# A cross-partition maximum on PE instead of POOL, and second-layer weights loaded once, in place

## The diff under test

`w2` is loaded once, each block u into the place where the halves of block u + 2 will stand, so a block's high half may be written only when block u - 2 has been split. The staging blocks, now five, serve `w1` alone. The maximum over partitions is made by a multiplication that spreads a column over a 128 x 128 tile of ones, a PE transpose into the bank `psF[0]`, and a DVE reduction. The first `up` waits for that reduction. All the tables of beats are replaced by others (not shown: only numbers, and the order of the same items).

```diff
-SLOTS = 6
+SLOTS = 5
+SPARE = 2
@@ tables
-PAIR_AT = [0.09, 76.36, 141.33, ...]
+PAIR_AT = [-29.29, 101.28, 186.66, ...]
@@ buffers
-        w2h, w2l = sb("w2h", [P, NU, N], F16), sb("w2l", [P, NU, N], F16)
+        w2s = sb("w2s", [P, NU + SPARE, 2, N], F16)
+        spread = sb("spread", [P, P], F32)
+        s_w2in = [sem(f"w2in{u}") for u in range(NU)]
+        def w2_raw(u):
+            return w2s[:, u + SPARE, :, :].rearrange("p h n -> p (h n)").bitcast(F32)
+        def w2_split(eng, u):
+            eng.wait_ge(s_w2lp if u in POOL_LOW else s_w2lo, low_count(u))
@@ sync
-            wloads = [(w1, u) for u in range(NU)] + [(w2, u) for u in range(NU)] * 2
             def load_weights(n):
-                if n < len(wloads):
-                    src, u = wloads[n]
+                u = n % NU
+                if n < NU:
                     if n >= SLOTS:
-                        wait_weights(eng, n - SLOTS)
-                    eng.dma_start(stage[:, n % SLOTS, :], src[u]).then_inc(s_w[n % SLOTS], 16)
+                        w1_split(eng, n - SLOTS)
+                    eng.dma_start(stage[:, n % SLOTS, :], w1[u]).then_inc(s_w[n % SLOTS], 16)
+                elif n < 2 * NU:
+                    eng.dma_start(w2_raw(u), w2[u]).then_inc(s_w2in[u], 16)
@@ gpsimd
-            def w2_all():
-                eng.wait_ge(s_gc, 2)
-                eng.partition_all_reduce(gmax[:, 1:2], gmax[:, 0:1], P, RMAX).then_inc(s_gall, 1)
-                eng.wait_ge(s_gall, 1)
@@ scalar
             def w2_high(u):
-                n = 2 * NU + u
-                eng.wait_ge(s_w[n % SLOTS], 16 * (n // SLOTS + 1))
-                eng.wait_ge(s_gc, 7)
-                act(w2h[:, u, :], stage[:, n % SLOTS, :], ACT.Copy, scale=w2scale[:, u:u + 1]).then_inc(s_w2hi, 1)
+                eng.wait_ge(s_w2in[u], 16)
+                eng.wait_ge(s_gc, 9)
+                if u >= SPARE:
+                    w2_split(eng, u - SPARE)
+                act(w2s[:, u, 0, :], w2_raw(u), ACT.Copy, scale=w2scale[:, u:u + 1]).then_inc(s_w2hi, 1)
@@ vector, w2_largest and w2_scale
+                eng.tensor_scalar(spread[:, :], spread[:, :], gmax[:, 0:1], None, ALU.mult).then_inc(s_gc, 1)
...
                 eng.wait_ge(s_gall, 1)
+                eng.tensor_reduce(gmax[:, 1:2], psF[0][:, 0:P], AX_X, ALU.max).then_inc(s_gc, 1)
@@ tensor
+            def w2_all():
+                eng.wait_ge(s_gc, 3)
+                eng.transpose(psF[0][:, 0:P], spread[:, :], idf[:, :]).then_inc(s_gall, 1)
...
+                    if t == 0 and u == 0:
+                        eng.wait_ge(s_gc, 4)
```

More of the change, by code:

```diff
@@ L42 @@
 RES = 6
[L45 to L114, removed]
-             (63.35, "weigh_high"), (63.67, "weigh_low"), (63.69, "recip_in"), (68.79, "normed"),
-             (70.94, "residual"), (72.66, "res_stats"), (74.04, "res_sum"), (78.8, "res_power"), (91.45, "y"),
-             (94.17, "y_high"), (97.77, "y_low"), (101.23, "turn_x2"), (104.19, "rank"), (111.89, "rank_high"),
-             (113.62, "rank_low"), (115.19, "mask", 0), (115.47, "pick", 0), (116.16, "mask", 1),
-             (122.35, "pick", 1), (124.17, "mask", 2), (127.18, "pick", 2), (127.99, "mask", 3),
-             (153.4, "pick", 3), (178.63, "turn_mask")]
@@ new lines @@
+PAIR_FIRST = [(-315.35, "power"), (-269.71, "stats"), (-263.97, "xn"), (-252.19, "xn_high"), (-247.7, "ctx_high"),
+              (-234.73, "xn_low"), (-231.07, "proj_q"), (-230.29, "stats_sum"), (-229.99, "ctx_low"),
+              (-180.83, "q_high"), (-178.13, "proj_k"), (-148.15, "k_high"), (-148.08, "q_low"),
+              (-144.11, "proj_v"), (-141.42, "k_low"), (-137.27, "v_scale"), (-103.48, "energy", 0),
+              (-103.29, "v_high"), (-98.43, "energy_max", 0), (-94.44, "v_low"), (-93.64, "energy", 1),
+              (-92.95, "energy_exp", 0), (-87.51, "energy_max", 1), (-86.83, "energy", 2),
+              (-85.97, "energy_max", 2), (-82.27, "p_high", 0), (-66.69, "energy_exp", 1), (-54.37, "energy", 3),
+              (-53.91, "p_high", 1), (-52.59, "p_low", 0), (-51.4, "energy_exp", 2), (-47.75, "turn_high", 0),
+              (-36.58, "p_low", 1), (-34.26, "z_ctx"), (-29.52, "turn_low", 0), (-28.35, "turn_v"),
+              (-27.63, "turn_low", 1), (-27.55, "turn_high", 1), (-17.71, "energy_max", 3), (-16.57, "p_high", 2),
+              (-13.09, "p_low", 2), (-11.17, "turn_high", 2), (-8.82, "energy_exp", 3), (-8.53, "p_high", 3),
+              (3.73, "turn_high", 3), (4.21, "turn_low", 2), (5.47, "p_low", 3), (11.82, "turn_low", 3),
+              (14.89, "recip"), (19.29, "weigh_high"), (19.34, "recip_out"), (22.59, "load"), (36.22, "recip_in"),
+              (36.95, "z_add"), (47.89, "weigh_low"), (48.66, "normed"), (59.28, "residual"), (60.81, "res_power"),
+              (60.91, "y"), (64.35, "y_high"), (68.77, "res_stats"), (73.51, "y_low"), (74.56, "res_sum"),
+              (88.24, "turn_x2"), (89.87, "rank"), (124.38, "rank_high"), (127.59, "rank_low"),
+              (143.92, "mask", 0), (146.6, "pick", 0), (154.85, "mask", 1), (160.12, "pick", 1),
+              (179.44, "mask", 2), (183.69, "pick", 2), (189.64, "mask", 3), (215.63, "pick", 3),
+              (229.62, "turn_mask")]
@@ new lines @@
+PAIR_SECOND = [(-178.89, "ctx_high"), (-167.63, "power"), (-158.17, "stats"), (-155.71, "ctx_low"),
+               (-134.72, "xn"), (-133.73, "proj_k"), (-131.63, "xn_high"), (-131.36, "xn_low"),
+               (-130.91, "stats_sum"), (-124.03, "proj_q"), (-114.17, "q_high"), (-108.76, "k_high"),
+               (-102.83, "q_low"), (-100.64, "load"), (-99.96, "k_low"), (-99.89, "proj_v"), (-99.62, "v_scale"),
+               (-97.27, "energy", 0), (-83.44, "v_high"), (-82.36, "v_low"), (-80.69, "energy_max", 0),
+               (-76.96, "energy_exp", 0), (-72.27, "p_high", 0), (-65.68, "turn_v"), (-62.17, "energy", 1),
+               (-51.96, "energy", 2), (-50.61, "energy_max", 1), (-49.44, "p_low", 0), (-44.58, "z_ctx"),
+               (-44.11, "turn_high", 0), (-40.9, "energy_max", 2), (-40.61, "energy_exp", 1),
+               (-34.16, "energy", 3), (-30.52, "p_high", 1), (-21.35, "turn_low", 0), (-17.52, "energy_exp", 2),
+               (-16.6, "turn_high", 1), (-15.74, "p_low", 1), (-13.18, "p_high", 2), (-11.01, "turn_high", 2),
+               (-10.45, "energy_max", 3), (-8.64, "energy_exp", 3), (-7.46, "z_add"), (13.01, "recip"),
+               (16.8, "turn_low", 1), (17.83, "p_high", 3), (21.15, "p_low", 2), (25.64, "recip_out"),
+               (26.22, "turn_high", 3), (39.52, "turn_low", 2), (41.91, "p_low", 3), (49.75, "turn_low", 3),
+               (50.25, "weigh_high"), (54.22, "recip_in"), (65.84, "weigh_low"), (66.21, "normed"),
+               (76.4, "residual"), (79.75, "res_stats"), (80.47, "res_power"), (80.65, "res_sum"), (85.86, "y"),
+               (86.37, "y_high"), (91.76, "y_low"), (94.1, "turn_x2"), (95.21, "rank"), (104.38, "rank_high"),
+               (112.38, "rank_low"), (112.6, "mask", 0), (120.08, "pick", 0), (121.46, "mask", 1),
+               (129.23, "pick", 1), (129.59, "mask", 2), (133.3, "pick", 2), (138.43, "mask", 3),
+               (142.74, "pick", 3), (150.28, "turn_mask")]
@@ new lines @@
+PAIR_ITEMS = [(-153.14, "load"), (-110.23, "ctx_high"), (-94.54, "stats"), (-90.87, "stats_sum"),
+              (-82.38, "power"), (-71.9, "ctx_low"), (-55.77, "xn"), (-51.65, "proj_k"), (-48.82, "xn_high"),
+              (-41.55, "xn_low"), (-40.94, "k_high"), (-39.26, "proj_q"), (-35.03, "q_high"), (-34.52, "k_low"),
+              (-29.64, "q_low"), (-29.29, "z_ctx"), (-26.59, "proj_v"), (-22.69, "v_scale"), (-16.5, "v_high"),
+              (-14.38, "energy", 0), (-14.29, "v_low"), (-6.78, "turn_v"), (-6.36, "energy_max", 0),
+              (-4.83, "energy_exp", 0), (-2.74, "energy", 1), (-0.65, "energy_max", 1), (4.96, "energy", 2),
+              (5.31, "p_high", 0), (6.65, "energy_exp", 1), (11.48, "p_low", 0), (11.56, "energy_max", 2),
+              (14.39, "energy", 3), (15.24, "p_high", 1), (16.76, "turn_high", 0), (19.82, "turn_low", 0),
+              (20.11, "p_low", 1), (20.29, "energy_exp", 2), (22.56, "turn_high", 1), (23.06, "p_high", 2),
+              (23.49, "energy_max", 3), (24.9, "z_add"), (32.87, "energy_exp", 3), (35.44, "turn_low", 1),
+              (39.04, "p_low", 2), (39.47, "p_high", 3), (39.82, "recip"), (46.64, "p_low", 3),
+              (47.84, "turn_high", 2), (50.18, "turn_high", 3), (54.88, "recip_out"), (55.17, "weigh_high"),
+              (56.43, "turn_low", 2), (59.3, "turn_low", 3), (61.87, "weigh_low"), (61.96, "recip_in"),
+              (65.88, "normed"), (71.82, "residual"), (72.01, "res_stats"), (74.38, "res_sum"),
+              (79.74, "res_power"), (80.68, "y_high"), (81.87, "y"), (84.02, "y_low"), (92.71, "turn_x2"),
+              (101.94, "rank"), (109.56, "rank_high"), (112.29, "rank_low"), (112.85, "mask", 0),
+              (120.84, "pick", 0), (123.53, "mask", 1), (130.63, "pick", 1), (137.23, "mask", 2),
```

(107 more changed lines are left out.)

56 lines of the change are left out of this document (removed), and 107 rows, old and new, of tables (TILE_FIRST, TILE_ITEMS, TILE_LAST, WEIGHT_ITEMS).

## The computation

```python
# attention, N = 512 positions, C = 64 channels, per batch element; Q = layernorm(x), K = V = ctx
q = Wq @ Q + bq;  k = Wk @ ctx + bk;  v = Wv @ ctx + bv
attention = softmax(q.T @ k)                      # 512 x 512
x = x + tanh(g_xattn) * (gamma * (v @ attention.T) + ctx)
# feed-forward over the last axis (512), per row of layernorm(x)
inter = xf @ c1_w.T @ c2_w.T                      # rank 16, 1792 wide
idx = argmax(inter.reshape(-1, 56, 32), axis=-1)  # one unit in each block of 32
h = relu(w1[idx] . xf);  out = sum(h * w2t[idx])
x = x + tanh(g_ffn) * out
```

## Where the time went without the edit

| what | value |
|---|---|
| median of 3 runs | 560.06 us (559.32 to 561.68) |
| the profiled execution's own time | 560.13 us |
| its span in the profile | 558.0 us |
| PE busy | 474.6 us (85%) |
| DVE busy | 424.8 us (76%) |
| ACT busy | 336.4 us (60%) |
| POOL busy | 183.6 us (33%) |
| loads into `stage` | 42 of 256 KB, 3.2 us to landing |

### One profiled run, no edit

The page is one execution under the profiler, slowest core; times in us unless marked ns, Lnnn a source line. Parts: engine busy times, 40 slices in busy tenths (PEclk is TensorE's granted clock), DMA queues, the critical chain, the costliest instruction groups (busy, mean ns, idle before and its releaser), DMA issues.

```text
span 558.0 us, 9301 instructions
## 1 busy us (share of the span) xinstructions
PE 474.6 (85%) x3140; PEld 297.5 (53%) x3140; DVE 424.8 (76%) x647; ACT 336.4 (60%) x624; POOL 183.6 (33%) x179
## 2 busy tenths in 40 slices
PE   2305535189999999999999999999999999999997
PEld 1202222137754776477647754775467546754863
DVE  2856568779989998988889889888979898834211
ACT  4878776658856676667666756675658575410110
POOL 5445251666751313131414141314141323020000
PEclk9965657559999999999999999999999999999999
DMA  7899799688967785777676847574949392921000
GB/s 241 215 195 219 183 252 189 140 189 209 172 143 151 158 144 129 154 140 142 126 157 122 161 118 165 122 160 115 150 78 184 94 153 76 168 73 37 20 1 38
DMA packets 220095, 79.27 MB, mean 142 GB/s; under 512 B 205584, under 2 KB 206224, under 8 KB 220048
## 3 DMA queue, kind: packets, MB, share of 16 engines
q1 hardware_dynamic: 220048, 78.68, 66.8%
HBM read 25.10 MB, written 4.26 MB: 53 GB/s over the span
## 4 chain that ended last, share of the span: by engine, by line
PE 61%; DVE 10%; DMA 8%; issue 6%; SPq 6%; ACT 5%; POOL 3%; DVEq 0%; POOLq 0%; ACTq 0%
PE psF L1126 8%; PE psF L1128 7%; PE psF L1127 7%; PE psF L1110 7%; PE psF L1111 6%; PE psF L1112 6%; PE psA L1057 4%; SPq L483 4%; PE ring L1040 3%; PE ring L1008 3%; DMA pt<-ph 3%; PE psM L1092 2%; DMA w1s<-w 2%; PE psF L1107 2%; PE psA L1067 2%
## 5 line engine op out<-in xcount | busy, mean ns | idle before, releaser
L1110 PE MATMUL psF<-x,w1s 128*128 128x256 f16 x448 | 122.3, 273 | 0.0
L1111 PE MATMUL psF<-x,w1s 128*128 128x256 f16 x448 | 122.1, 273 | 0.0
L1112 PE MATMUL psF<-x,w1s 128*128 128x256 f16 x448 | 122.1, 273 | 0.0
L688 ACT ACTIVATE pe<-ring,nmax 128x512 f32<-128x512 f32 x128 | 86.1, 679 | 17.2 <-DVE nmax L867 17.2
L1126 PE MATMUL psF<-w2h,hh 128*128 128x512 f16 x224 | 85.6, 382 | 0.9 <-DVE hl L973 0.9
L877 DVE SCALAR_TENSOR_TENSOR ph<-pe,ph 128x1024 f16<-128x1024 f32 x64 | 81.9, 1280 | 5.5 <-ACT ph L699 3.2
L867 DVE TENSOR_REDUCE nmax<-ring 128x2 f32<-128x1024 f32 x64 | 78.0, 1219 | 9.9 <-PE ring L1040 9.4
L1127 PE MATMUL psF<-w2h,hl 128*128 128x512 f16 x224 | 84.9, 379 | 0.0
L1128 PE MATMUL psF<-w2l,hh 128*128 128x512 f16 x224 | 84.9, 379 | 0.0
L699 ACT ACTIVATE ph<-pe 128x1024 f16<-128x1024 f32 x64 | 67.3, 1052 | 1.6 <-DMA pt<-ph 0.7
L747 ACT ACTIVATE hh<-psF 128x512 f16<-128x512 f32 x56 | 33.0, 590 | 57.7 <-PE psF L1112 57.5
(11 more groups left out here) (118 smaller groups left out, 860.3 us busy)
## 6 DMA issues: line engine op xcount, KB each, us to landing
stage<-in_w SPq DMA_DIRECT2D x42, 256.0 KB, 3.2
ct<-in_ctx SPq DMA_DIRECT2D x16, 256.0 KB, 3.0
xt<-in_x SPq DMA_DIRECT2D x16, 256.0 KB, 2.9
rows<-spare SPq DMA_DIRECT2D x32, 128.0 KB, 2.9
out<-res SPq DMA_DIRECT2D x16, 256.0 KB, 3.0
pt<-ph SPq DMA_TRANSPOSE x128, 3.2
hl<-in_c SPq DMA_DIRECT2D x1, 896.0 KB, 5.0
hh<-in_c SPq DMA_DIRECT2D x1, 256.0 KB, 5.7
```

The costliest lines, as they stand in the source:

```text
L688: act(pe[:, n % ESLOTS, k, :], bank(7 * p + 3 + i)[:, k, :], ACT.Exp, bias=nmax[:, n % 4, k:k + 1], accum_out=ssum[:, p % 4, col:col + 1]) ...
L1110: mm(o, w1s[:, 0, c, cols], xh, start=False, stop=False)
L1111: mm(o, w1s[:, 1, c, cols], xh, start=False, stop=False)
L1112: last = mm(o, w1s[:, 0, c, cols], xl, start=False, stop=(c == NC - 1))
```

## Measured

The edit hardly moved the run time (-0.46%).

The changed kernel takes 557.7 us (median of 20 runs, 555.24 to 559.76); the kernel before took 559.7 us in runs beside it (median of 20). The ratio is 0.9954, with a 95% interval of 0.9939 to 0.997: faster by 2.0 us by the medians, just short of half a per cent, where 8 us had been forecast.

What follows compares the result with a forecast made beforehand. PE was taken to bound the kernel from about 160 us on, with DVE at 90%, so start-up savings move the end: 560 less 5 (maximum) less 4.5 (loads) plus 1.5 (order), or 552 us, range 540 to 565.

Steps and rivals of the forecast that it cites:

- The maximum over the partitions: Start-up: a PE transpose and DVE reduction of about 1 us replace POOL's 6.9 us stand; 4 to 6 us gained.
- the 14 loads: Start-up: 14 loads into staging blocks, 256 KB each, fall away; 3 to 6 us gained for turns and loads behind.
- The end moves by as much as the start-up gets shorter: From about 160 us on, PE is busy without a break and instructions are only reordered, so start-up savings reach the end.
- 1 to 2 us for the new order: Cost at w2: high halves wait for low halves two blocks back, and PE stands in line for the maximum.
- The slow side: ACT stands at w2 high halves behind POOL's low halves; new order costs full stage 2%; 572 us, slower at 0.19.

## Afterwards

### Why the prediction was wrong in its size

Forecast were 552 us and a gain of 8 us; measured were 557.7 us and 2.0 us. The direction and the range (540 to 565 us) held.

**The main cause.** The maximum over the partitions was counted at 4 to 6 us and brought about 1 us by itself. With the PE maximum put alone into the kernel before, with the old order and both loads of w2, the time was 558.93 us against 560.0 us of the kernel before beside it: 1.1 us by the medians. The ratio is 0.9987 with an interval of 0.9964 to 1.001, so a gain isn't resolved, and more than 2.0 us is outside the interval. The second term that was too large is the 14 loads, counted at 3 to 6 us: put back as DMA alone into the changed kernel they cost 2 to 3 us. The two terms were measured in different orders of the items, so they give no exact sum, but they account for most of the 6 us that are missing.

**"POOL stands 6.9 us for the maximum, 4 to 6 us are gained": this step failed.** The 6.9 us ran from the start of the POOL instruction to the use of its result by DVE, and that end was set by DVE's list. With the PE maximum alone in the old order, the transpose was done at 91.6 us and DVE still took the result at 97.7, having worked all the while. POOL did stand, for 8.06 us behind its 0.38 us instruction, but less hung on it than was counted. Without the stand, POOL made the low half of the context 10.0 us sooner; pair 1's residual then waited for DVE and came 3.9 us sooner, and the first feed-forward matmul 1.8 us sooner. What the POOL instruction costs depends on the order: put back into the changed kernel, it kept POOL standing for 5.99 us ahead of it and 7.70 us behind it, and the kernel took 568.52 us, 10.8 us more.

**In the changed kernel** the start-up became only 3.8 us shorter, measured at pair 3's normalisation on DVE (151.7 us in place of 155.5). The new order starts the maximum at 97.3 us, where POOL had started it at 90.6, so the scale of w2 came no sooner: its first step starts at 98.4 us, before at 97.5. It is tempting to call this the reason, since pair 3 follows the halves of w2: with the halves pushed together to begin 14 us later, pair 3 came 9.0 us later. But it is not shown. With the PE maximum alone in the old order the scale came at 98.0 us and pair 3 at 152.0 us all the same (in an execution 2.3 us under the median of that kernel), and a kernel with the new order and an earlier maximum was not run.

**"The end moves by as much as the start-up gets shorter, since the later stage is only reordered": this held only roughly.** In the two traces the start-up became 3.8 us shorter and the whole 2.1 us. The stretch from pair 3 to pair 14 grew by 3.9 us (312.2 us in place of 308.3), and the rest, up to the last store, shrank by 2.3 us, together 1.6 us lost. All three kernels run in the old order took 307.8 to 309.2 us from pair 3 to pair 14, all five in the new one 311.6 to 313.6 us. The matmuls between these marks are the same, but PE was busy with them for 310.2 us in place of 306.7. A loss over the whole stretch is not shown: from pair 3 to the last store the old order took 400 to 403 us and the new 401 to 403 us. Which of the moved items costs the 3.9 us stays open. Nor was PE busy without a break to the end: between 400 and 500 us it stood idle for 3.4 us in the kernel before. And the mark must be chosen well: with the halves of w2 moved behind pair 1, PE's first feed-forward matmul came 3.9 us earlier and the kernel took 569.45 us, 11.7 us more than the changed one, because pair 3 came 9.0 us later.

**"The 14 loads are worth 3 to 6 us": somewhat too high.** Put back as DMA alone into the changed kernel, they made it 560.56 us: 2.9 us more, or 2.2 us by the ratios. Part of it very likely came through SP, which issues the DMAs: there the transposing DMA of pair 1's mask was issued 3.3 us after the mask was complete, behind other issues.

**"1 to 2 us for the new order": this term left out what the order brings.** The prediction weighed only ACT's line at the halves and PE's line at the maximum. The old order did not suit the new mechanisms: with the old tables, except for the halves of w2, and the new mechanisms, five staging blocks among them, the kernel took 569.61 us. ACT's wait for the transposing DMAs of w1 between 20 and 50 us rose there from 2.9 to 11.3 us. Taken back by itself inside the new order, the PE maximum is worth 10.8 us and the single load of w2 2 to 3 us. These worths do not add up, as each depends on the order; the new order without either mechanism was not run.

**The slow side** that the prediction named, ACT in line at the halves of w2 with the order costing the full stage 2%, did not come about. Of its second part there is the 3.9 us on the 308 us from pair 3 to pair 14, 1.3%, of which 2.3 us came back behind pair 14.

### What to carry to other kernels

A gap between an instruction's start and the use of its result is a latency only if the user stood waiting; look at what the user did in the gap before counting it as a gain. When engines work through fixed lists, a mechanism and the order belong together: a shorter step brings little while its user keeps its place in the list, and a new list for the start-up should not be applied to the steady stage without counting that stage again. Read a start-up at a mark behind which all kernels take nearly the same time, here the fourth pair (400 to 403 us to the last store in all eight), not at the first matmul of the next phase; and compare stretches between two marks only with the rest in view, since what a reordering loses in one it can give back in the next.
